# Row maxima of an attention block, for two heads at once with 64-row matmuls

## What was changed

Row maxima are computed from q_hi and k_hi alone, for both heads of a unit. Head 0 lies in partitions 0 to 63 and head 1 in 64 to 127, so a step M now issues two matmuls with 64 rows each, on the two halves of the array, into two banks. The 12 steps M of the next unit are spread over both stages of the present one, behind its projections: 7 in the even stage and 5 in the odd one. One step R for each unit turns the maxima of both heads. The steps of both lists are in a new order. The last unit has no M and R, and the first unit's maxima, for both heads, are all taken before the loop. The waits for stacked q and k move from the row maxima to the scores.

```diff
-    if last and r == 2:
-        gone |= {"Q"}
-    if last and r == 3:
-        gone |= {"M", "R", "V"}
-    even = "M0 M1 M2 Q0 M3 M4 Q1 M5 S0 C0 S1 Q2 M6 S2 M7 S3 Q3 M8 S4 S5 O0 S6 M9 S7 S8 M10 S9 M11 O1 B0 R0 S10 S11"
-    odd = "M0 M1 T0 T1 M2 M3 Y0 M4 V0 M5 S0 S1 M6 V1 S2 M7 S3 S4 O0 S5 M8 M9 C0 S6 M10 Y1 S7 S8 M11 O1 S9 R0 S10 B0 S11"
+    if last and r >= 2:
+        gone |= {"Q", "M", "R", "V"}
+    even = "Q0 Q1 C0 O0 S0 Q2 S1 Q3 S2 S3 M0 S4 M1 O1 S5 M2 S6 M3 S7 M4 S8 S9 M5 S10 M6 S11 B0"
+    odd = "S0 M7 S1 C0 T0 S2 T1 S3 M8 Y0 S4 V0 M9 S5 O0 S6 Y1 M10 S7 V1 M11 S8 O1 R0 S9 S10 S11 B0"
...
-                def max_scores(g, u, b, s, n):
+                def max_scores(u, b, n):
                     if n == 0:
-                        pe.wait_ge(s_q_stacked, 64 * u + 64)
-                        pe.wait_ge(s_k_stacked, 32 * u + 32)
+                        pe.wait_ge(s_hi, 4 * u + 4)
                     i, c, w = MAX_PIECES[n]
-                    pe.matmul(ps_m[:, n % RING_M, 0:w], T1[:, b, s, P * i:P * i + P], K1[:, b, s, c:c + w],
-                              start=True, stop=True).then_inc(full["M"], 1)
+                    for s in range(2):
+                        (o0, o1), k = OWN[s], 2 * n + s
+                        pe.matmul(ps_m[:, k % RING_M, 0:w], T1[o0:o1, b, s, P * i:P * i + P], K1[o0:o1, b, s, c:c + w],
+                                  start=True, stop=True).then_inc(full["M"], 1)
...
-                def max_turned(g, s, bank):
-                    pe.wait_ge(s_max_all, g + 1)
-                    pe.transpose(ps_r[0:IT, bank, 0:P], mx[:, s, :], identf[:]).then_inc(full["R"], 1)
+                def max_turned(u, bank):
+                    pe.wait_ge(s_max_all, u + 1)
+                    pe.transpose(ps_r[0:2 * IT, bank, 0:P], mx[:].rearrange("q s i -> q (s i)"), identf[:]
+                                 ).then_inc(full["R"], 1)
...
-                def scores(g, b, s, n):
-                    if n == 0:
-                        pe.wait_ge(s_m_rows, 32 * g + 32)
+                def scores(g, u, b, s, n):
+                    if n == 0 and s == 0:
+                        pe.wait_ge(s_q_stacked, 64 * u + 64)
+                        pe.wait_ge(s_k_stacked, 32 * u + 32)
+                        pe.wait_ge(s_m_rows, 64 * u + 64)
...
                         if kind == "M":
 
-                            pe.wait_ge(s_max, NM * (g + 1) + i - RING_M + 1)
-                            max_scores(g + 1, 2 * p + (r + 1) // 2, (r + 1) // 2 % 2, (r + 1) % 2, i)
+                            pe.wait_ge(s_max, NM2 * u1 + 2 * i + 2 - RING_M)
+                            max_scores(u1, b1, i)
```

More of the change, by code:

```diff
@@ L57 @@
 NM = len(MAX_PIECES)
+NM2 = 2 * NM
 SCORE_PIECES = [(j, c, min(512, P * (8 - j) - c)) for j in range(8) for c in range(0, P * (8 - j), 512)]
@@ L74, in ring_counts @@
         "V": (4, 2 * (r // 2 + 1) + i + 1),
-        "R": (4, r + 2),
+        "R": (2, r // 2 + 2),
         "T": (4, 2 * (r // 2 - 1) + i + 1),
@@ L206, in build @@
             mx = sbm("mx", [P, 2, IT])
-            mh = sbm("mh", [IT, 2, P], F32R)
-            ml = sbm("ml", [IT, 2, P], F32R)
+            mh = sbm("mh", [2 * IT, P], F32R)
+            ml = sbm("ml", [2 * IT, P], F32R)
             rec = sbm("rec", [P, IT])
@@ L259, in stack_k, with max_rows @@
                         sp.dma_start(K1[t0:t1, b, s, :].bitcast(F32), K1[o0:o1, b, s, :].bitcast(F32)).then_inc(s_k_stacked, 16)
-                def max_rows(g, b, s):
-                    t0 = OTHER[s][0]
+                def max_rows(u, b):
                     for n, (part, ready) in enumerate(((mh, s_mh), (ml, freed["R"]))):
-                        sp.wait_ge(ready, g + 1)
-                        sp.dma_start(T2[t0 + n:t0 + n + 1, b, s, :].bitcast(F32).rearrange(
-                            "o (t i) -> o t i", i=P), part[:, s, :].bitcast(F32)).then_inc(s_m_rows, 16)
+                        sp.wait_ge(ready, u + 1)
+                        for s in range(2):
+                            t0 = OTHER[s][0]
+                            sp.dma_start(T2[t0 + n:t0 + n + 1, b, s, :].bitcast(F32).rearrange(
+                                "o (t i) -> o t i", i=P), part[IT * s:IT * s + IT, :].bitcast(F32)).then_inc(s_m_rows, 16)
                 stack_q(0, 0)
                 stack_k(0, 0)
-                max_rows(0, 0, 0)
+                max_rows(0, 0)
                 sp.wait_ge(s_const, 9)
@@ L297, in body @@
                         if kind == "R":
-                            max_rows(4 * p + r + 1, (r + 1) // 2 % 2, (r + 1) % 2)
+                            max_rows(u1, b1)
                 run_bodies(sp, body)
@@ L404, in v_low, with row_max @@
                                       v_hi[:, b, 4 * i:4 * i + 4, :, 0:DH], ALU.subtract).then_inc(freed["V"], 1)
-                def row_max(g, s, n):
+                def row_max(u, n):
                     i, c, w = MAX_PIECES[n]
[L408 to L416, removed]
-                    if n == NM - 1:
-                        dve.wait_ge(s_max, NM * g + NM)
-                        dve.tensor_tensor(mx[:, s, :], mx_half[:, s, 0, :], mx_half[:, s, 1, :], ALU.max
-                                          ).then_inc(s_max_all, 1)
@@ L422, in max_split @@
[L422 to L426, removed]
+                    for s in range(2):
+                        k = 2 * n + s
+                        dve.wait_ge(full["M"], NM2 * u + k + 1)
+                        dst = mx_half[:, s, c // 512, i:i + 1]
+                        if c + w == P * (i + 1):
+                            dve.sem_inc(s_carry_max, 1)
+                            dve.tensor_tensor_reduce(junk[:, k % RING_M, 0:w], ps_m[:, k % RING_M, 0:w],
+                                                     mask_rows[:, 512 - w:], 1.0, -3.0e38, ALU.add, ALU.max, dst
+                                                     ).then_inc(s_max, 1)
+                        else:
+                            dve.tensor_reduce(dst, ps_m[:, k % RING_M, 0:w], AX_X, ALU.max).then_inc(s_max, 1)
@@ new lines, in row_max, with max_split @@
+                    if n == NM - 1:
+                        dve.wait_ge(s_max, NM2 * u + NM2)
+                        dve.tensor_tensor(mx[:], mx_half[:, :, 0, :], mx_half[:, :, 1, :], ALU.max).then_inc(s_max_all, 1)
+                def max_split(u, bank):
+                    dve.wait_ge(full["R"], u + 1)
+                    dve.tensor_scalar(mh[:], ps_r[0:2 * IT, bank, 0:P], -1.0, None, ALU.mult).then_inc(s_mh, 1)
+                    dve.wait_ge(s_mh, u + 1)
+                    dve.scalar_tensor_tensor(ml[:], ps_r[0:2 * IT, bank, 0:P], -1.0, mh[:].bitcast(F32),
@@ L449, in _ @@
                 for i in range(NM):
-                    row_max(0, 0, i)
-                max_split(0, 0, RING["pro"][(0, "R", 0)][0])
+                    row_max(0, i)
+                max_split(0, RING["pro"][(0, "R", 0)][0])
                 def body(p, name):
@@ L458, in body @@
                         if kind == "M":
-                            if i == 0 and not (name == "first" and r == 0):
-                                dve.wait_ge(full["R"], g)
-                            row_max(g + 1, (r + 1) % 2, i)
+                            if i == 0:
+                                dve.wait_ge(full["R"], u1)
+                            row_max(u1, i)
                         if kind == "R":
-                            if not (name == "first" and r == 0):
-                                dve.wait_ge(s_m_rows, 32 * g)
-                            max_split(g + 1, (r + 1) % 2, bank)
+                            dve.wait_ge(s_m_rows, 64 * u1)
+                            max_split(u1, bank)
                         if kind == "O":
@@ L584, in values @@
                     last.then_inc(full["V"], 1)
-                def max_scores(g, u, b, s, n):
+                def max_scores(u, b, n):
                     if n == 0:
+                        pe.wait_ge(s_hi, 4 * u + 4)
+                    i, c, w = MAX_PIECES[n]
+                    for s in range(2):
+                        (o0, o1), k = OWN[s], 2 * n + s
[7 more added lines that the diff above has]
+                    if n == 0 and s == 0:
                         pe.wait_ge(s_q_stacked, 64 * u + 64)
                         pe.wait_ge(s_k_stacked, 32 * u + 32)
-                    i, c, w = MAX_PIECES[n]
-                    pe.matmul(ps_m[:, n % RING_M, 0:w], T1[:, b, s, P * i:P * i + P], K1[:, b, s, c:c + w],
-                              start=True, stop=True).then_inc(full["M"], 1)
-                def max_turned(g, s, bank):
-                    pe.wait_ge(s_max_all, g + 1)
-                    pe.transpose(ps_r[0:IT, bank, 0:P], mx[:, s, :], identf[:]).then_inc(full["R"], 1)
-                def scores(g, b, s, n):
-                    if n == 0:
-                        pe.wait_ge(s_m_rows, 32 * g + 32)
+                        pe.wait_ge(s_m_rows, 64 * u + 64)
```

(16 more changed lines are left out.)

## The program it belongs to

```python
x = x + layernorm(attention(layernorm(x)))   # 2 x 1024 tokens of 128, 16 heads of 64, causal
x = x + layernorm(moe(layernorm(x)))         # top 1 of 8 experts, 128 -> 512 -> 128
# attention:
score = jnp.einsum('bihd,bjhd->bijh', q, k) / D ** 0.5
masked_score = score * mask + 1e+30 * (mask - 1.0)
wmat = jax.nn.softmax(masked_score, axis=2)
out = jnp.einsum('bijh,bjhd->bihd', wmat, v)
```

## Where the time went without the edit

| | |
|---|---|
| time, median of 3 runs | 696.89 us (695.5 to 698.27) |
| span of the profiled execution | 695.4 us |
| TensorE matmul busy | 563.9 us (81%) |
| TensorE weight load busy | 457.4 us (66%) |
| VectorE busy | 468.3 us (67%) |
| GpSimd busy | 382.3 us (55%) |
| ScalarE busy | 330.9 us (48%) |
| row-max matmuls, 384 | 148.0 us busy, mean 424 ns |

### One profiled run, no edit

How to read it: one execution, slowest core, us unless ns; L and a number is a source line. 1 busy time by engine, 2 the same in 40 slices (tenths; PEclk the granted TensorE clock), 3 DMA queues, 4 the chain that set the end, 5 groups by cost and what they waited for, 6 DMA issues and landing times. The chain is left out here.

```text
span 695.4 us, 17363 instructions
## 1 busy us (share of the span) xinstructions
PE 563.9 (81%) x5898; PEld 457.4 (66%) x5899; DVE 468.3 (67%) x1376; ACT 330.9 (48%) x725; POOL 382.3 (55%) x387
## 2 busy tenths in 40 slices
PE   1797989898998989999999989898999726029890
PEld 1445777777786877778786868777778715029780
DVE  7685868686868787777868687877876475104562
ACT  1443636454646556564646465565644324015550
POOL 8005657474767676555667676755559540531344
PEclk9778999999999999999999999999999965559996
DMA  4423223141404050513324050505120040563530
GB/s 113 91 61 88 64 65 82 40 93 37 100 18 106 20 117 0 125 27 91 67 59 102 16 125 1 117 1 124 36 73 3 25 123 2 217 175 120 178 122 13
DMA packets 36275, 52.83 MB, mean 76 GB/s; under 512 B 4193, under 2 KB 24196, under 8 KB 36241
## 3 DMA queue, kind: packets, MB, share of 16 engines
q1 hardware_dynamic: 34704, 49.21, 27.6%
q0 software_dynamic: 1536, 3.19, 1.3%
HBM read 12.66 MB, written 6.90 MB: 28 GB/s over the span
## 5 line engine op out<-in xcount | busy, mean ns | idle before, releaser
L348 POOL TENSOR_TENSOR probs_lo<-probs 128x1024 f16<-128x1024 f32 (+2 forms) x250 | 279.2, 1148 | 5.3
L529 ACT ACTIVATE probs<-banks 128x512 f32<-128x512 f32 (+3 forms) x384 | 171.4, 489 | 124.7 <-PE banks L605 120.6
L591 PE MATMUL banks<-K,T 128*128 128x512 f32 (+3 forms) x384 | 148.0, 424 | 31.5 <-DMA K<-K 28.7
L343 POOL TENSOR_SCALAR_AFFINE_SELECT probs<-probs 128x512 f32<-128x512 f32 x64 | 41.0, 641 | 210.9 <-ACT probs L529 210.9
L413 DVE CUSTOM_DVE_ANT_0 junk<-banks,mask_rows 128x512 bf16<-128x512 f32 (+3 forms) x256 | 119.9, 487 | 44.8 <-PE banks L591 42.3
L603 PE MATMUL banks<-T,K 128*128 128x512 f32 (+3 forms) x384 | 138.7, 369 | 0.8 <-ACT probs L529 0.5
L605 PE MATMUL banks<-T,K 128*128 128x512 f32 (+3 forms) x384 | 128.7, 346 | 0.0
L591 PEld LDWEIGHTS banks<-K,T 128*128 128x128 f32 x384 | 70.7, 197 | 78.8 <-DMA K<-K 22.3
L620 PE MATMUL banks<-v_hi,probs 128*128 128x65 bf16 x1152 | 113.1, 195 | 5.6 <-DVE probs_lo L486 3.4
L620 PEld LDWEIGHTS banks<-v_hi,probs 128*128 128x128 bf16 x1152 | 104.9, 98 | 14.9 <-issue 11.9
L622 PE MATMUL banks<-v_lo,probs 128*128 128x64 f16 x1152 | 112.5, 194 | 0.0
(11 more groups left out here) (133 smaller groups left out, 731.0 us busy)
## 6 DMA issues: line engine op xcount, KB each, us to landing
T<-q_lo SPq DMA_DIRECT2D x32, 256.0 KB, 3.8
T<-T SPq DMA_DIRECT2D x32, 256.0 KB, 4.9
K<-K SPq DMA_DIRECT2D x32, 256.0 KB, 4.4
w_now<-weights SPq DMA_DIRECT2D x24, 322.0 KB, 2.6
xs_rows<-blank SPq DMA_DIRECT2D x8, 390.0 KB, 2.8
W<-in_L_attn_W_qkv_dram SPq DMA_DIRECT2D x16, 192.0 KB, 4.3
weights<-in_L_ffn_W_dram SPq DMA_DIRECT2D x8, 256.0 KB, 2.7
aux<-xs_rows SPq DMA_DIRECT2D x1, 1584.0 KB, 8.1
```

The source lines that it names most:

```text
L348: pool.tensor_tensor(probs_lo[:, s, part], probs[:, s, part], probs_hi[:, s, part], ALU.subtract).then_inc(s_plo, 1)
L529: act.activation(probs[:, s, OFF[j] + c:OFF[j] + c + w], ps_s[:, n % RING_S, 0:w], ACT.Exp, scale=SCALE).then_inc(s_exp, 1)
L591: pe.matmul(ps_m[:, n % RING_M, 0:w], T1[:, b, s, P * i:P * i + P], K1[:, b, s, c:c + w], start=True, stop=True).then_inc(full["M"], 1)
```

## Timing with the edit

The edit cost 10.6% of the run time.

The changed kernel takes 771.12 us (768.19 to 771.92, 4 runs) beside 697.46 us for the kernel before in the same job: a ratio of 1.1057, 95% interval 1.1026 to 1.1088. This lies above the range that was given, and on the other side of the time before.

A forecast was written before the change was run, and what follows sets the result against it. TensorE's in-order queue was taken as the bound, so its waits count, with VectorE pacing it behind Q3. 697 - 25 - 33 + 33 + 24 = 696, less about 6 for waits on maxima: 690 us, range 668 to 716.

The forecast's parts named there:

- Two 64-row matmuls side by side: Attention loop, row-max matmuls: if two truly overlap, half their streaming goes, 2 us saved per unit, 33 us in all.
- The rival: Row-max matmuls: 64-row ones neither overlap nor follow 128-row ones without a gap; 33 us lost, about 715 us; slower 0.37.
- The wait for the stacked k: TensorE's largest wait in the loop, before row-max matmuls, 24.7 us over 14 occurrences: on the path and removed, saving 25 us.
- 33 and 24 us: Even stages: first value products ahead of first scores wait, 33 us over the loop; first maxima wait, 24 us in all.
- The 24 us: Even stages: first maxima wait for k's high part and VectorE, 1 to 2 us per unit, 24 us in all.
- The odd stage was to give most of it back: Odd stage, relieved of seven row-max steps' worth of work, gives most of it back; no separate size given.
- A quarter of the waits on maxima: TensorE's waits on maxima in the loop, 18.4 and 17.3 us: a quarter taken to go, about 6 us.
- GpSimd was to hold up the first value products: Even stages: value products need GpSimd's select and four subtractions, 0.63 + 6.17 us; TensorE waits some 2.2 us, 33 over the loop.

## Looking back

### Why the prediction was wrong

- **The main cause.** The kernel is 74 us slower for two reasons of about equal size. Kept in the old order, the 64-row matmuls alone made it 737.37 us; kept at 128 rows, the new order alone made it 736.29 us; each against 695.65 us. The first adds time in which TensorE is held by its own work, the second time in which it stands idle.
- **Two 64-row matmuls side by side were to save 33 us.** This is the step that failed. They do run at once, and the row-max matmuls' busy time fell from 148.0 to 88.5 us. But each pair stands alone between 128-row matmuls. A 384-wide pair holds TensorE 0.37 us where two 128-row matmuls take 0.35, and its edges cost 0.09 us going in and 0.12 us coming out. Of the twelve pairs of a unit only three come out ahead, 512 wide ones for which TensorE had waited anyway. The form costs 34.8 us in the new order (771.12 us against 736.29) instead of saving 33: some 20 us by the pairs and their edges, 1.35 us for each of 15 units, and the rest by falls of the clock to 1.2 GHz for about 3 us behind an idle stretch, which 10 of 15 units of the changed kernel have. The Trainium skill, TensorEngine Tiling (Array Packing), section Tiling Modes, says that changing the tiling mode drains TensorE. The delays at the edges agree with this; the load of the next weights also begins later there, and the two were not separated. The Trainium skill's same page, section Theoretical Speedup, gives up to twice the rate for a dimension of 64 or less. No such gain shows here, with one pair at a time.
- **The rival had the direction and not the size.** The prediction's strongest other way took the 33 us as lost if the 64-row matmuls neither overlap nor follow without a gap, and came to about 715 us; its own sum gives 723 (690 and 33). They overlap, and the gaps cost more than the overlap gives. With plus 35 in place of minus 33 the same sum would have come to about 758 us.
- **The wait for the stacked k was to go, 25 us.** It went: with 64 rows in the old order no wait for that DMA is left, in a kernel that is 42 us slower all the same, since TensorE is then busy with its own work for 70 of 70 us.
- **The new order was to cost 33 and 24 us, less the 25.** That is 32 us net, and it measured 40.6 us with 128 rows, so the size was near. Some 8 us of it lie ahead of the loop, where the maxima of both heads are now taken before the first score (44.8 us before, 53.4 us after), which the sum left out. The 24 us were for the first maxima, waiting for k's high part and for VectorE: in the changed kernel the maxima wait 10.0 us for the one and 25.7 us for the other. The odd stage was to give most of it back, and gave 3.0 us per unit of the 8.3 that the even stage lost.
- **A quarter of the waits on maxima was to go, 6 us.** A quarter of the two rows that the prediction added (18.4 and 17.3 us) is 9 us, not 6, and they are waits of weight loads. They didn't shrink: in the changed kernel the same waits are 54.3 us.
- **GpSimd was to hold up the first value products by 2.2 us in each unit.** TensorE did wait 2 us there, but for a PSUM bank that VectorE frees: in one unit GpSimd's four subtractions ended at 379.81 us, 0.3 us after TensorE ran out of work, and TensorE went on at 381.40. And the wait was no cost by itself: with this step moved behind four pieces of scores the kernel took 767.53 us, at most a few us less, and the scores waited for the rows of maxima instead, 34.1 us in 15 units. With the maxima ended earlier as well, and 128 rows, it took 733.71 us, beside 736.29 with 128 rows alone, and the projections waited for their banks.
- **What the new order costs.** It adds idle time: a unit with 128 rows in the new order takes 34.3 us and TensorE is busy for 29.7 of them, before 31.7 and 29.6. Before, the maxima of an even stage, half of a unit's, all belonged to a head whose q and k were there already, and they stood between the projections, covering the way of each one through ScalarE and VectorE to a free bank. Taken for both heads at once, the maxima depend on the projections of their own stage, stand behind the last of them, and wait there for k's high part and for VectorE, while nothing is left to cover the projections. With pairs of 128-row maxima between the projections again, on data that were there already, the kernel took 694.68 us, 41.6 us less than the same kernel in the new order, and a unit 31.7 us with TensorE busy for 29.65. This run moved the first value products as well, but moving them alone had brought 3.6 us. It also freed the maxima from the projections of their own stage, and how much of the gain is this and how much the cover was not separated; it subtracts another unit's maxima, so it shows the cause and is no kernel to use. Whether the projections could be made a unit earlier, so that the true maxima can stand there, wasn't tried.

### What to carry to other kernels

Two half-height matmuls at once, alone between full-height ones, cost TensorE more at the edges, in sum, than the overlap gives; so price the change of height per group, start to start. Whether many such pairs in a row pay was not measured here. Before work is moved behind the step on which it depends, ask what it was covering where it stood. And where one wait is taken away and another of the same size comes up at the same place, the place lacks independent work: put some there, rather than hunt the waits.

### What was not expected of the hardware

- Matmuls with 64 rows, on partitions 0 to 63 and 64 to 127, start 3 to 4 ns apart and run at once; a 512-wide pair leads to the next 128-row score after 0.43 us, where one 128-row matmul takes 0.23 and two take 0.46, or 0.57 behind a wait.
- The granted clock fell to 0.50 behind an idle stretch of about 2 us in 10 of 15 units of the changed kernel, and in few with 128 rows, though TensorE waits as long at the same place. What makes the difference is open.
- In the run with only the 64-row form changed, TensorE counts as busy for 70.00 of 70 us and gets less done than at 65.84: its busy share doesn't tell how well it is used.
